# Gates divided in the exponent, q/k/v projections from rounded parts, and the orders of the engines written anew

## The chip, the core and the metric

The kernel runs on one core of one Trainium2 chip. The metric is the device time of one execution in microseconds (us), lower is better.

## What is computed

`x` has 32 batches of 256 tokens by 256 features, all float32. With `cond` a vector per batch:

```
y  = x * (1 + sigmoid(W2 silu(W1 cond)))            # the Haar transform and back is a scaling by the gate
q, k, v = y Wq', y Wk', y Wv' + biases, rotated      # 16 heads of 16
x1 = x + rotated_back(softmax(q k' / 4) v) Wo' + bo
f, i = sigmoid(x1 Wf' + bf), sigmoid(x1 Wi' + bi)
fn, in_ = f / (f + i + 1e-8), i / (f + i + 1e-8)
L  = cumsum over tokens of log(fn + 1e-8)
hidden = cumsum(exp(L_last - L_before) * in_ * (x1 Wh' + bh)) + exp(L) * cond
logits = hidden @ gate_w; top 2 of 8 experts, weights by softmax
out = x1 + sum over the 2 experts of weight * (silu(h Wg) * (h Wu)) Wd
```

## The kernel before, in words

**Two parts.** First a pipeline over the 32 batches, then the feed-forward layer over 136 blocks of 128 sorted token rows. Between them lies a drain, in which the last batches go through the late stages.

**The pipeline.** `STAGE_NAMES` (lines 57 to 67) gives each piece of work of a batch a stage, 0 to 7. In step t each engine works on batch t minus the stage of the piece. `all_steps` (line 385) runs each engine's `step` body: steps 0 to 9 unrolled, then a hardware loop of two steps, then the rest; TensorE, ScalarE, VectorE and GpSimd stop after step 34 (`DRAIN`) and go on with a `drain` body of their own. The order of the pieces inside a step is written out by hand in each engine's `step` function: SyncE 553, GpSimd 711, ScalarE 918, VectorE 1252, TensorE 1581. Each engine does its pieces in that order, and semaphores carry what depends on another engine. `JOBS` (line 82) gives the order in which pieces take the two PSUM banks `ps_job`; a piece waits until the one two places before it has been read out.

**A batch.** SyncE loads x; ScalarE scales it by the gate (828) into `y`; TensorE makes k, q (`project`, 1443) and v (`values`, 1531) from `y` and the weights in fp32. ScalarE adds the bias (774), GpSimd rotates q and k (630 to 637), and ScalarE and VectorE split them into three bfloat16 parts (811, 816, and 1065, 1070, which show as line 1030, the helper `tt`). SyncE writes the parts to DRAM and loads them back by rows. TensorE makes scores per head twice: once for the row maxima (`max_scores`, 1502; VectorE reduces them, 1060, 16 times a batch), once turned, with the maxima subtracted (`scores`, 1484; ScalarE exponentiates, 787). Then come probabilities times values (1480), the division, rotation back on GpSimd, `Wo`, and the residual (1215).

**The gates.** TensorE projects f, i and h (1452); ScalarE applies the sigmoid (774); VectorE adds f, i and EPS into `rc` (1095) and takes two reciprocals of 128x256 (1101); GpSimd multiplies f and i by it (663, 664); ScalarE takes Ln (873); VectorE sums it by a scan (1169); ScalarE takes the exponentials (883, 884); VectorE multiplies i by the candidate (1157) and by the scaling (1176, shown as 1030), scans that (1185) and adds the decayed condition (1192). TensorE turns the result, makes logits and ranks; VectorE picks the top two and the places; GpSimd scatters the rows (706) by indirect DMA.

**Weights of the experts.** Each matrix (4 MB, four loads, line 464) is loaded as float32 and split into two fp32r parts: ScalarE rounds (835, 841), VectorE subtracts (1080, 1085, shown as 1030). The gate matrix has memory of its own, `gate_mem`, and is loaded in steps 4 to 7; the up matrix takes the memory of q, k and y, and is loaded in step 33 (`UP_STEP`). The splitting is done in the drain and at the start of the feed-forward part. There a product is three products of fp32r parts (1690, 1715).

**Memory and weights of the first projections.** `wq`, `wk`, `wv` and `y` are float32 in `stage_mem`; `project` makes 4 products of 128x128 by 128x256 each.

## Time and profile before

| | us |
|---|---|
| median of 3 runs | 1752.5 (1746.14 to 1755.05) |
| the profiled execution | 1752.91 |
| its span | 1751.0 |

The rows of the trace are quoted further below. PE is TensorE (PEld its weight loads), DVE VectorE, ACT ScalarE, POOL GpSimd, SP SyncE. Each fp32 product shows as two records in a row of the timeline or the chain (x8 is four products). "mid_mem", "stage_mem" and "att_mem" are large buffers in which many tiles lie, so that a row says the line and the shape, not the tile.

### The profile page before, as it was taken

The page shows a single profiled execution, that of the slowest core. Times are in us where ns is not written, and L with a number is a line of the kernel's source. Part 1 is how long each engine was busy: PE and PEld are TensorE (multiplying, and loading weights), DVE is VectorE, ACT ScalarE, POOL GpSimd, SP SyncE. Part 2 cuts the span into 40 slices and gives each one's busy share as a digit, 9 for nine tenths or more (in the row PEclk, how much of TensorE's full clock was granted, in tenths as well). Part 3 has the DMA queues.
Part 4 walks back from the last instruction along what each step waited for, and adds up shares of the span by engine and source line. Part 5 has one row for each costly group of instructions (what it writes and reads, how often), then busy time and mean ns, then how long its engine had stood idle before and what let it go on. Part 6 is the DMA issues. An engine that isn't in the chain of part 4 may idle for free.

```text
span 1751.0 us, 38901 instructions
## 1 busy us (share of the span) xinstructions
PE 1585.5 (91%) x10530; PEld 1249.5 (71%) x10531; DVE 1426.1 (81%) x2915; ACT 1157.7 (66%) x1947; POOL 964.4 (55%) x844
## 2 busy tenths in 40 slices
PE   3889999999999999999998845999999999999997
PEld 3467776767676777677676634888888888888886
DVE  3678999999999999999999686777777777777775
ACT  2467787878787878888887772555555555555554
POOL 3475887777777878787876451333333333333333
PEclk8799999999999999999999876999999999999998
DMA  5455444444434353535354233333333333333332
GB/s 166 118 145 140 132 142 116 132 124 120 127 114 135 108 141 106 149 106 148 107 146 147 98 116 99 57 58 54 58 53 55 56 56 56 56 56 56 56 56 34
DMA packets 144485, 174.83 MB, mean 100 GB/s; under 512 B 18096, under 2 KB 128944, under 8 KB 139440
## 3 DMA queue, kind: packets, MB, share of 16 engines
q1 hardware_dynamic: 118128, 137.94, 28.3%
q0 software_dynamic: 25728, 35.67, 11.7%
q8 instruction: 28, 0.46, 0.1%
q10 hardware_dynamic: 576, 0.56, 0.1%
q14 instruction: 25, 0.20, 0.0%
HBM read 102.98 MB, written 70.59 MB: 99 GB/s over the span
## 4 chain that ended last, share of the span: by engine, by line
PE 55%; DVE 21%; issue 8%; ACT 3%; DMA 1%; DVEq 1%; POOL 0%; POOLq 0%; ACTq 0%; SPq 0%
PE ps_st L1690 11%; PE ps_st L1715 11%; PE ps_job L1727 7%; DVE mx L1060 6%; PE ps_job L1452 5%; PE ps_job L1731 4%; PE ps_sm L1706 3%; PE ps_job L1480 3%; PE ps_job L1539 3%; DVE mid_mem L1030 3%; DVE mid_mem L1185 2%; PE ps_sm L1517 2%; PE ps_st L1498 2%; PE ps_sm L1699 2%; DVE stage_mem L1030 2%
## 5 line engine op out<-in xcount | busy, mean ns | idle before, releaser
L747 POOL DMA_INDIRECT out_rows<-ysb,xb x136 | 212.0, 1559 | 472.4 <-DVE ysb L1397 412.9
L1060 DVE TENSOR_REDUCE mx<-ps_sm 128x2 f32<-128x512 f32 x512 | 335.7, 683 | 31.8 <-PE ps_sm L1517 31.3
L999 ACT CAST wd_parts<-wd_all 128x1024 fp32r x136 | 142.6, 1048 | 289.6 <-PE ps_job L1731 289.4
L1030 DVE TENSOR_TENSOR wd_parts<-wd_all,wd_parts 128x1024 fp32r<-128x1024 f32 x136 | 166.7, 1226 | 183.8 <-ACT wd_parts L999 183.4
L787 ACT ACTIVATE att_mem<-ps_st 128x1024 f32<-128x1024 f32 x256 | 264.3, 1034 | 3.1 <-PE ps_st L1498 2.1
L1715 PE MATMUL ps_st<-wu_high,xb_T 128*128 x544 | 203.8, 415 | 0.0
L1690 PE MATMUL ps_st<-wg_high,xb_T 128*128 x544 | 194.0, 397 | 6.2 <-issue 4.9
L1517 PE MATMUL ps_sm<-scores_mem 96*128 96x256 bf16 x1024 | 187.5, 280 | 11.9 <-DVE mx L1060 6.9
L630 POOL TENSOR_TENSOR mid_mem<-stage_mem 128x512 f32<-128x512 f32 x64 | 86.1, 1345 | 166.8 <-ACT stage_mem L774 166.5
L1452 PE MATMUL ps_job<-mid_mem 128*128 128x256 f32 x736 | 177.1, 383 | 0.0
L706 POOL DMA_INDIRECT sorted_rows<-hrow,slots x128 | 128.9, 1007 | 82.0 <-DVE slots L1250 42.8
L1498 PE MATMUL ps_st<-scores_mem 98*128 98x256 bf16 x1024 | 157.6, 277 | 0.8 <-ACT att_mem L787 0.8
L1480 PE MATMUL ps_job<-att_mem 128*32 128x256 f32 x2048 | 139.4, 390 | 20.9 <-ACT att_mem L787 20.8
L1452 PEld LDWEIGHTS ps_job<-mid_mem 128*128 128x128 f32 x736 | 132.4, 190 | 28.0 <-issue 12.3
L1727 PE MATMUL ps_job<-wd_parts,gu_T 128*128 128x512 f32 x544 | 146.7, 391 | 2.2 <-ACT gu_T L1020 2.2
L1517 PEld LDWEIGHTS ps_sm<-scores_mem 96*128 96x128 bf16 x1024 | 92.1, 99 | 70.0 <-DVE mx L1060 34.8
L1452 PE MATMUL ps_job<-stage_mem 128*128 128x256 f32 x512 | 126.5, 392 | 12.3 <-ACT stage_mem L828 11.3
L774 ACT ACTIVATE stage_mem<-ps_job,small_sb 128x256 f32<-128x256 f32 x128 | 53.6, 470 | 111.2 <-PE ps_job L1452 111.2
L1690 PEld LDWEIGHTS ps_st<-wg_high,xb_T 128*128 128x128 f32 x544 | 103.2, 190 | 26.7 <-issue 8.3
L1452 PEld LDWEIGHTS ps_job<-stage_mem 128*128 128x128 f32 x512 | 100.2, 197 | 27.7 <-ACT stage_mem L828 9.9
L1727 PEld LDWEIGHTS ps_job<-wd_parts,gu_T 128*128 128x128 f32 x544 | 102.1, 188 | 24.8 <-ACT gu_T L1020 2.4
L1498 PEld LDWEIGHTS ps_st<-scores_mem 98*128 98x128 bf16 x1024 | 95.8, 98 | 28.0 <-issue 12.4
(206 smaller groups left out, 3840.6 us busy)
## 6 DMA issues: line engine op xcount, KB each, us to landing
scores_mem<-k_parts SPq DMA_DIRECT2D x384, 64.0 KB, 2.4
xb<-sorted_rows SPq DMA_DIRECT2D x136, 136.0 KB, 2.1
k_parts<-stage_mem SPq DMA_DIRECT2D x32, 384.0 KB
q_parts<-stage_mem SPq DMA_DIRECT2D x32, 384.0 KB
scores_mem<-q_parts SPq DMA_DIRECT2D x32, 384.0 KB, 5.0
stage_mem<-in_xT SPq DMA_DIRECT2D x32, 256.0 KB, 2.8
scores_mem<-q_parts SPq DMA_DIRECT2D x32, 256.0 KB, 5.4
mid_mem<-in_xT SPq DMA_DIRECT2D x32, 256.0 KB, 2.7
```

Source lines behind the costliest of these rows:

```text
L747: pool.indirect_dma_start(out=out, out_offset=bass.IndirectOffsetOnAxis(ap=xb[:, n.par, ROW_ID:ROW_ID + 1].bitcast(U32), axis=0), in_=ysb[ ...
L787: act.activation(probs[:, at:at + 2], ps_st[u % 2][:], ACT.Exp, scale=SCALE).then_inc(a_exp.sem, 1)
L999: act.copy(wd_parts[:, :, 0], wd_all[:, bass.ds(column, 2 * FF)].rearrange("p (k d) -> p k d", k=4)).then_inc(f_wh.sem, 1)
L1030: return v.tensor_tensor(o, a, b, op)
L1060: v.tensor_reduce(mx[:, :, h], ps_sm[h % 2][:], AX.X, ALU.max).then_inc(v_max.sem, 1)
L1452: last = pe_.matmul(bank_of(name, b)[:, c * NT:c * NT + NT], w[:, k, c * P:c * P + P], x(b)[:, k], start=(k == 0), stop=(k == 1))
L1480: last = pe_.matmul(bank[f"pv{g}"][32 * j:32 * j + 32, 0:NT], v_aug[:, b.par, NH * k + h], probs[:, h % 8, k], start=(k == 0), stop=(k == 1))
L1498: last = pe_.matmul(ps_st[u % 2][:, n, k], k_rows[0:SCORE_ROWS, b.par, h, k * P:k * P + P], q_rows[0:SCORE_ROWS, b.par, h], start=True, st ...
L1517: last = pe_.matmul(ps_sm[h % 2][:, c], q_rows[0:SPLIT_ROWS, b.par, h, c * P:c * P + P], k_rows[0:SPLIT_ROWS, b.par, h], start=True, stop= ...
L1690: last = pe_.matmul(ps_g[n_g.par % 2], xb_T[:, n_g.par % 2, part, k], w[:, bass.ds(at + k * FF, FF)], start=(k == 0 and n == 0), stop=(k = ...
L1715: last = pe_.matmul(ps_u[n_g.par % 2], xb_T[:, n_g.par % 2, part, k], w[:, bass.ds(at + k * FF, FF)], start=(k == 0 and n == 0), stop=(k = ...
L1727: pe_.matmul(ps_y[n_d.par % 2][:, 0:2 * D], gu_T[:, 0, k], wd_parts[:, k].rearrange("p x d -> p (x d)"), start=(k == 0), stop=False)
```

## The change

1. The gates: VectorE adds f, i and EPS as before (now `gate_total`), and adds `EPS * gate_total` to f in a second instruction. The two reciprocals and GpSimd's two products go. ScalarE takes the Ln of both; the scan sums `Ln(f') - Ln(total)`; GpSimd adds the total's logarithm to the sum, one instruction, and the exponential of that gives a scaling in which i is divided too.
2. q, k and v: the weights are rounded once at the start (ScalarE) with their rest (VectorE); each step VectorE makes `y_low` in two instructions; a projection is 12 products in fp32r instead of 4 in fp32.
3. `y`, `y_low` and the split weights lie where `gate_mem` is, so the gate matrix is loaded in step 33, ahead of the up matrix, in the same queue.
4. The stages (9 instead of 8), `JOBS` and the orders of all five engines are new. In the drain, VectorE rotates the last batch's outputs and adds its total instead of GpSimd. VectorE's splitting of expert weights: before, four gate pieces and one up piece in the drain; after, two gate pieces in the drain, then two gate pieces and one up piece after the tables, and three up pieces in the first block.
5. The last load of down weights is moved ahead of the writes of pad rows.

```diff
@@ STAGE_NAMES and JOBS
-    "ld_x y",
-    "k q sk1 sq1 sk2 sq2 a_k a_q ck0 cq0 ck1 cq1 g_k g_q",
...
+    "ld_x",
+    "k q yl sk1 sq1 sk2 y a_k a_q ck0 cq0 ck1 cq1 g_k g_q",
...
-JOBS = ["pv2", "i", "f", "k", "mt", None, "v", "q", "pv3", "rank", "tr0", "tr1", "h", "pv0", "hid", "lg",
-        "aro", "x1", "pv1", "wo"]
+JOBS = ["pv2", "f", "i", "pv3", "k", "q", "v", "mt", "tr0", "tr1", "hid", "rank", "x1", None, "pv0", "h",
+        "aro", "wo", "pv1", "lg"]
@@ SyncE
+                load_residual(n("ld_res"))
                 load_max(n("ld_mx"))
                 load_keys(n("ld_k1"), 1)
-                load_residual(n("ld_res"))
+                store_x1(n("st_x1"))
                 load_x(n("ld_x"))
...
-                if s.i is None and 4 <= s.offset < 4 + PARTS:
-                    load_experts(gate_mem, w_gate, s.offset - 4, gate_w_in)
                 if s.i is None and s.offset == UP_STEP:
...
+                    for n in range(PARTS):
+                        load_experts(gate_mem, w_gate, n, gate_w_in)
                     for n in range(PARTS):
                         load_experts(stage_mem, w_up, n, up_w_in)
...
+            load_experts(wd_all, w_down, PARTS - 1, down_w_in)
             sp.wait_ge(ends_ready, 1)
             for e in range(PAD_HALF):
...
-            load_experts(wd_all, w_down, PARTS - 1, down_w_in)
@@ GpSimd
-            def normal_gates(d):
+            def with_total(d):
                 if d.there:
-                    pool.wait_ge(v_rc.sem, v_rc.of(d))
-                    pool.tensor_tensor(fg[:], fg[:], rc[:], ALU.mult)
-                    pool.tensor_tensor(ig[:], ig[:], rc[:], ALU.mult).then_inc(g_gate.sem, 1)
+                    pool.wait_ge(v_cum.sem, v_cum.of(d))
+                    pool.tensor_tensor(gate_total[:], lc[:, :, 0:NT], gate_total[:], ALU.add).then_inc(g_gate.sem, 1)
...
+                scatter(n("scat"))
                 rope_k(n("g_k"))
-                normal_gates(n("gates"))
                 rope_q(n("g_q"))
                 rope_outputs(n("g_o"))
-                scatter(n("scat"))
+                with_total(n("gates"))
                 rope_values(n("g_v"))
@@ ScalarE
-                    act.activation(lr[:], fg[:], ACT.Ln, bias=eps_sb[:, 0:1]).then_inc(a_ln.sem, 1)
+                    act.activation(lr[:], fg[:], ACT.Ln)
+                    act.activation(gate_total[:], gate_total[:], ACT.Ln).then_inc(a_ln.sem, 1)
...
+            act.wait_ge(consts_in, CONSTS)
+            act.copy(w_high_all[:], w_in[:]).then_inc(qkv_high, 1)
@@ VectorE
+            v.wait_ge(qkv_high, 1)
+            tt(w_low_all[:], w_in[:], w_high_all[:].bitcast(F32), ALU.subtract).then_inc(qkv_low, 1)
...
+            def inputs_rest(y_):
+                if y_.there:
+
+                    v.wait_ge(v_y.sem, v_y.of(y_))
+                    for k in range(2):
+                        last = v.scalar_tensor_tensor(out=y_low[:, y_.par, k], in0=x_in[:, k], scalar=g1[:, k, bass.ds(y_.index, 1)],
+                                                      in1=y[:, y_.par, k].bitcast(F32), op0=ALU.mult, op1=ALU.subtract)
...
-            def reciprocal(d, k):
+            def raised_forget(d):
...
-                    v.reciprocal(rc[:, k], rc[:, k]).then_inc(v_rc.sem, 1)
+                    v.scalar_tensor_tensor(out=fg[:], in0=gate_total[:], scalar=EPS, in1=fg[:],
+                                           op0=ALU.mult, op1=ALU.add).then_inc(v_raised.sem, 1)
...
-                        last = v.tensor_tensor_scan(lc[:, k, 1:NT + 1], ones_row[:], lr[:, k], 0.0, ALU.mult, ALU.add)
+                        last = v.tensor_tensor_scan(lc[:, k, 1:NT + 1], lr[:, k], gate_total[:, k], 0.0, ALU.add, ALU.subtract)
@@ VectorE, after the tables and in the first block
-            up_low(1)
-            up_low(2)
+            gate_low(2)
+            gate_low(3)
+            up_low(0)
...
                     if n_x.i is None and n_x.offset == 0:
+                        up_low(1)
+                        up_low(2)
                         up_low(3)
@@ VectorE's drain
+            def last_rope_outputs():
...
+                tt(t1[:], flat, ro[:, 0], ALU.mult).then_inc(v_steps, 1)
+                tt(t2[:], flat, ro[:, 1], ALU.mult).then_inc(v_steps, 1)
...
+                tt(to[:, :, 0], t1v[:, :, :, 0], t1v[:, :, :, 1], ALU.add).then_inc(v_steps, 1)
...
+                tt(to[:, :, 1], t2v[:, :, :, 0], t2v[:, :, :, 1], ALU.add).then_inc(g_o.sem, 1)
...
             def drain():
+                places(last(4))
+                take_logits(last(3))
+                top_two(last(3))
                 scaled_info(last(2))
...
-                gate_low(0)
                 normalise(last(0), 0)
                 normalise(last(0), 1)
-                gate_low(1)
+                last_rope_outputs()
...
@@ TensorE
+            def project_inputs(s, name, n):
...
+                    products = ((w_high[n], y), (w_high[n], y_low), (w_low[n], y))
+                    for c in range(2):
+                        for k in range(2):
+                            for at, (w, x) in enumerate(products):
+                                last = pe_.matmul(bank[name][:, c * NT:c * NT + NT], w[:, k, c * P:c * P + P], x[:, b.par, k],
+                                                  start=(k == 0 and at == 0), stop=(k == 1 and at == 2))
```

The orders of a step after the change, by the names of `STAGE_NAMES` (aex is `shares`, with the sigmoid; rm and ms are the row maxima and their scores; hm, hs, hf make `hid`):

```
VectorE  sq2 places lgc top rm11 rm12 yl hm hs hf rm13 gsum gsum1 rm14 rm15 mxs vlin mxr rm0 norm0 rm1 rm2
         norm1 rm3 rm4 ranks rm5 rm6 sk1 rm7 sq1 cum info rm8 sk2 rm9 resid rm10
TensorE  ms12 st7 pv2 f i ms13 ms14 pv3 k q ms15 v mt ms0 tr0 ms1 ms2 tr1 hid st0 ms3 ms4 st1 rank ms5 x1
         ms6 st2 ms7 st3 pv0 h ms8 ms9 aro st4 st5 wo ms10 pv1 st6 lg ms11
ScalarE  ov1 exp6 y exp7 ov2 aex a_f a_i ov3 a_k a_q ln ck0 a_hid exp0 exp1 a_x1 cq0 exp2 ck1 ov0 exp3 a_at
         cq1 exp4 exp5 dec
```

## Rows read from the trace of the kernel before

**Rows 1.** The page, busy time of each engine over the span
```profile
PE 1585.5 (91%) x10530; PEld 1249.5 (71%) x10531; DVE 1426.1 (81%) x2915; ACT 1157.7 (66%) x1947; POOL 964.4 (55%) x844
```

**Rows 2.** Windows, ten steps, then the drain: PE, PEld, DVE, ACT, POOL busy, PEclk, DMA, GB/s
```profile
570.00:868.00 298.00, 277.11 (x2186) 209.99 (x2183) 287.59 (x601) 240.15 (x391) 233.15 (x221) 1.00 0.45 125
...
1020.00:1050.00 30.00, 13.85 (x60) 11.02 (x60) 24.42 (x62) 19.84 (x27) 17.05 (x17) 0.67 0.42 159
```

**Rows 3.** Groups by line and shape, VectorE, the same ten steps (busy, mean | idle)
```profile
L1060 DVE TENSOR_REDUCE mx<-ps_sm 128x2 f32<-128x512 f32 x161 | 105.8, 683 | 5.3 <-PE ps_sm L1517 5.3
...
L1101 DVE RECIPROCAL mid_mem<-mid_mem 128x256 f32<-128x256 f32 x20 | 33.4, 1706 | 0.0
...
L1185 DVE TENSOR_TENSOR_SCAN mid_mem<-ones_row,mid_mem 128x256 f32<-128x256 f32 x20 | 20.9, 1084 | 1.1 <-DVE mid_mem L1030 1.0
...
L1030 DVE TENSOR_TENSOR mid_mem<-mid_mem 128x512 f32<-128x512 f32 x10 | 15.7, 1567 | 0.0
...
L1169 DVE TENSOR_TENSOR_SCAN mid_mem<-ones_row,mid_mem 128x256 f32<-128x256 f32 x20 | 12.6, 672 | 0.0
...
L1192 DVE SCALAR_TENSOR_TENSOR mid_mem<-mid_mem,small_sb 128x256 f32<-128x256 f32 x20 | 8.8, 482 | 0.5
...
L1095 DVE SCALAR_TENSOR_TENSOR mid_mem<-mid_mem 128x512 f32<-128x512 f32 x10 | 6.8, 683 | 0.0
```

**Rows 4.** Groups by line and shape, ScalarE and GpSimd, the same ten steps
```profile
L873 ACT ACT_TABLE_LOAD x10 | 12.8, 1283 | 0.2
...
L873 ACT ACTIVATE mid_mem<-mid_mem,eps_sb 128x512 f32<-128x512 f32 x10 | 7.2, 722 | 0.1
...
L630 POOL TENSOR_TENSOR mid_mem<-stage_mem 128x512 f32<-128x512 f32 x20 | 27.4, 1372 | 33.6 <-ACT stage_mem L774 33.6
...
L664 POOL TENSOR_TENSOR mid_mem<-mid_mem 128x512 f32<-128x512 f32 x11 | 13.9, 1268 | 0.0
```

**Rows 5.** The chain: start, time, instruction; four products in fp32, four in fp32r
```profile
626.43 1.73 PE ps_job L1452 x8
...
1084.18 0.47 PE ps_job L1731 x4
```

**Rows 6.** Timeline of the SP queue: start, length; maxima and weights
```profile
113.58 1.15 SPq L541 DMA_DIRECT2D scores_mem<-mx_rows  x2
...
180.31 0.46 SPq L464 DMA_DIRECT2D gate_mem<-in_w_gate  x1
...
266.89 1.18 SPq L541 DMA_DIRECT2D scores_mem<-mx_rows  x2
...
956.39 1.91 SPq L464 DMA_DIRECT2D stage_mem<-in_w_up  x4
...
980.06 1.14 SPq L541 DMA_DIRECT2D scores_mem<-mx_rows  x2
```

**Rows 7.** Line 464, the four loads of up weights: from issue to landing
```profile
DMA to landing us min/median/max: 5.1/8.1/11.1
```

**Rows 8.** Timeline, first step: weights' first use
```profile
16.94 3.75 PE L1452 MATMUL ps_job<-stage_mem 128*128 128x256 f32 x8 [1.82 <-ACT stage_mem L828]
```

**Rows 9.** Timeline of the drain, VectorE, GpSimd and ScalarE
```profile
1008.68 3.37 DVE L1101 RECIPROCAL mid_mem<-mid_mem 128x256 f32<-128x256 f32 x2
...
1012.19 3.37 DVE L1030 TENSOR_TENSOR wg_low<-gate_mem,wg_high 128x2048 fp32r<-128x2048 f32 x1
...
1016.88 3.25 POOL L630 TENSOR_TENSOR mid_mem<-att_mem,mid_mem 128x512 f32<-128x512 f32 x1 [0.21 <-DVE att_mem L1030]
...
1044.26 1.88 ACT L841 CAST wu_high<-stage_mem 128x2048 fp32r<-128x2048 f32 x1
```

**Rows 10.** The chain and the timeline, where the last stage begins
```profile
1061.70 7.45 DMA sorted_rows<-hrow,slots
...
1074.34 2.28 DVE L1030 TENSOR_TENSOR wu_low<-stage_mem,wu_high 128x2048 fp32r<-128x2048 f32 x1
...
1077.66 0.77 PE L1715 MATMUL ps_st<-wu_high,xb_T 128*128 x1
```

265 lines of the change are left out of this document (151 added, 114 removed), and 14 rows, old and new, of the table STAGE_NAMES.

## The prediction

> **What bounds the kernel now.** I read the page first for shares: TensorE is busy for 91% of the span, VectorE for 81% [rows 1]. This mixes stages, so I cut it. In ten steps of the pipeline, 298.0 us long, so 29.80 us a step, VectorE is busy for 287.59 us, TensorE for 277.11, ScalarE for 240.15 and GpSimd for 233.15 [rows 2]. A step of VectorE is 28.76 us of work and 1.04 us of gaps; half of the gaps, 5.3 us in ten steps, are waits of the row maxima for TensorE [rows 3]. So the pipeline is bound by VectorE's in-order work, with TensorE 1 us a step behind it. In the feed-forward part nothing is changed but its start.
>
> The sum is made against the profiled execution, 1752.91 us, of which the span is 1751.0. The median of the runs shown, 1752.5, is 0.4 us less.
>
> **The steady step, VectorE.** Two reciprocals of 1.706 us go, 3.41 us a step [rows 3]. The second instruction on the sum has the shape and kind of line 1095, 0.68 us; the two that make the rest of y have those of line 1192, 0.48 each, 0.96 together [rows 3]. The new scan of two tensors is priced at the present one's 0.67, since that has two inputs in SBUF too (line 1169). Net: -3.41 + 0.68 + 0.96 = -1.77 us a step.
>
> What instructions with two SBUF inputs cost beside GpSimd is the unknown. The product at line 1176 (shown as 1030, mid_mem from mid_mem) takes 1.567 us where the same shape takes 0.683 in line 1095, so 0.88 more; the scan of line 1185 takes 1.084 where line 1169 takes 0.672 [rows 3]. GpSimd is busy for 78% of the step and its instructions of this size take 1.27 us [rows 2, 4]. The three new instructions can thus each cost between 0 and 1.27 us more, and the new order may put the old ones at better or worse places: the two groups above hold 0.88 + 2 x 0.41 = 1.7 us a step that could go, or come a second time. Most groups of rows 3 stand near their short form, and GpSimd has one instruction of 1.27 us less to do [rows 4], so I take +0.2. The step becomes 29.80 - 1.77 + 0.2 = 28.2 us.
>
> **The steady step, the others.** TensorE: four fp32 products of 256 columns take 1.73 us, four fp32r products of 256 columns 0.47, so 0.118 each [rows 5]. A projection goes from 1.73 to 12 x 0.118 = 1.41, and three of them give 0.96 us back. TensorE's 27.7 us then become 26.8, under 28.2. ScalarE has one Ln more, 0.72 us, and in the new order sigmoid, Ln and exponential follow each other once a step where before there were four table loads, so a load of 1.28 us less [rows 4]; 24.0 becomes 23.5, and costs nothing, as VectorE and TensorE hide it. If they did not, it would be 0.6 us to the good. GpSimd's two products become one, which now waits for the scan; queued behind it is only the rotation of v, needed in the next step. The scattering stands first and waits for the places, which VectorE makes at the head of its step; behind it wait the rotations of k and q, whose input comes later anyway. GpSimd's idle time, 6.5 us a step, 3.4 of it waits for ScalarE's k and q [rows 2, 4], covers both waits; without that cover they would hold q and k back, and so the next step's scores.
>
> TensorE's order against that of weight loads is the place where a rule speaks against the change. The rows show 0.118 us from product to product with all 128 rows in use, little above the stream of 256 columns, so a weight load lies beside the product before it [rows 5]. The Trainium skill says otherwise (TensorE: Matmul & The Clock Gate, Part 3: Packing small matmuls): a weight load overlaps with running products only when it goes to other rows of the array. By it each of the 36 products would pay for its load as well; the sum by the rows has it at nothing, and this case's trace speaks for the rows.
>
> How many steps: the reciprocals are in steps 5 to 34, and step 34 is no longer bound by VectorE; 29 steps at -1.6 us are **-46 us**. Bounds: at 27.2 us a step (the stretched groups half relieved, TensorE just hiding) -75; at 29.3 (waits for TensorE take two thirds) -15.
>
> **Weights loaded last.** From the maxima of step 5 to those of step 10 it takes 153.31 us, which is 4.3 more than five steps of 29.80, and three of the four gate loads, the last at 180.31, lie there, ahead of keys in the same queue [rows 6]. Some of it is the pipeline filling, so between 0 and 4.3: I take **-3**. In step 33 the queue now gets 8 MB at once instead of 4. The four up loads are issued within 1.9 us and the slowest takes 11.1 us from issue to landing [rows 6, 7], so four are in after some 12 us and eight after 22 to 25; the next transfer that matters, the maxima of the last batch, is issued 23.7 us behind the first of them [rows 6], 22 with the shorter step. It just fits: 0, and up to +5. The residual of the next batch is issued behind the loads too, but is needed at the end of its step.
>
> **The start.** ScalarE must round 128x1536 words and VectorE subtract them: three quarters of 1.88 and of 2.28 us [rows 9, 10], 1.4 and 1.7, and y_low another 0.9, before the first product, at 16.94 us [rows 8]; the first projection takes 3.75 us there, at the half clock, and 12 short products would take 2 x 1.41 = 2.8. That is 1.4 + 1.7 + 0.9 - 0.9 = 3.1, less what overlaps: **+2**, between 0 and 5.
>
> **The drain.** It is a chain over all engines; VectorE is busy for 24.4 of 30 us in it and the clock of TensorE stands at 0.67 [rows 2]. Off VectorE: two pairs of reciprocals, 3.37 each, for two sums of 0.68, -5.4; three pieces of splitting of 2.28 (five before, one of them 3.37 beside GpSimd, now two), -6.8; off GpSimd the last rotation, of which the first product alone took 3.25 us beside VectorE, for some 2.3 us on VectorE, -3 [rows 9, 10]. On it: one more batch's logits, top two and places, 3.3 us by their rows of 0.15 to 0.6, the second Ln 0.72 and the total's 0.68, for GpSimd's two products of 1.27. That is about -14 if all lies on the path, 0 if other engines fill the gaps; the engines take turns there, so I take two thirds, **-9**.
>
> **The feed-forward's start.** Before, the last scatter landed 7.45 us after its issue, together with the last load of down weights, and the first product with up weights began at 1077.66, after one piece of splitting [rows 10]. Now the load comes earlier, -4 us, but three pieces stand in place of one before that product, +4.6, and one more stands behind the tables, beside the scatter, at nothing. **+0.5**, between -4 and +7.
>
> **Sum:** -46 - 3 + 2 - 9 + 0.5 = -55.5, so 1752.9 - 55.5 = 1697.4 us; I say **1698**.
>
> **Rivals.** (1) *The new order also takes the stretched instructions out of GpSimd's way*, and the step falls until TensorE stops it, at about 27.0 us: another -35, 1663. For it: rows 3 hold 1.7 us of stretch. Against: VectorE has three more such instructions. 0.12.
>
> (2) *Waits for TensorE take what VectorE frees.* TensorE was 1 us behind, and would be 1.4 behind; two in-order queues that wait on each other rarely both run full. Half to two thirds lost, step 29.0 to 29.3: 1721 to 1745. 0.13.
>
> (3) *VectorE against GpSimd, the slower side.* The reciprocals had one SBUF input and ran beside GpSimd; what replaces them has two. If each of the three new instructions is stretched like line 1176, by 0.88, that is +2.6 against -1.77, and 29 x 0.9 - 9.5 = +16: 1769. It decides from 0.6 us each on. For it: the row of 1.567. Against: others in rows 3 run at their short time. The Trainium skill has the rule for it (SBUF — State Buffer, Who interferes with whom): an instruction of VectorE with two SBUF inputs and one of GpSimd that reads SBUF exclude each other for the whole instruction. By that rule the stretch is a whole wait, and the trace's 0.88 under GpSimd's 1.27 agrees. 0.06.
>
> (4) *TensorE becomes the bound*, or the products do not do what they say (more than one pass each). If a product with its load costs 0.23 us (the stream and a load one after the other, two times 0.118), a projection takes 2.8, TensorE's step 27.7 + 3.1 = 30.8, and the sum is 29 x 1.0 - 9.5 = +20: 1772. It decides from 0.20 us a product on ((5.2 + 2.1) / 36). Against: rows 5. 0.04.
>
> My own case has 0.65; its own range is 1678 to 1718. The range for 8 in 10 takes in most of (1) and of (2): 1665 to 1735. About 0.5% (8.8 us) is what a measurement of this kernel can tell from no change: faster 0.88 (mine, 1 and nearly all of 2), same 0.05 (the rest of 2, some of 3 and 4), slower 0.07.
>
> **What would show it.** Ten steps of the new loop should last 280 to 284 us, with VectorE busy for 270 to 273 and three table loads a step; the twelve products of a projection 1.4 us in the chain; a reciprocal of 128x256 nowhere. The product at line 1176 and the new instructions tell of (1) and (3); VectorE's idle before the row maxima, over 1.5 us a step, of (2). A step of 29 us or more, or a hole of over 5 us before the last batch's scores while the expert weights land, would make the prediction wrong.

## The result and the profile after

The changed kernel takes 1727.0 us (median of 4 runs, 1726.8 to 1728.8), the kernel before 1750.2 us beside it: ratio 0.987, 95% interval 0.984 to 0.990. It is faster by 23 us where 54.5 were forecast (1752.5 - 1698). 1727 lies in the stated range of 1665 to 1735, but outside the 1678 to 1718 of the forecast's own case, and both signs came that it had named as making it wrong: a step of 29 us or more (29.43), and a hole of over 5 us before the last batch's scores (5.06). The profiled execution took 1728.84 us with a span of 1727.0, 24.0 us less than the span of before. The page and the windows, ten steps of the loop (as [rows 1, 2]):

```profile
PE 1577.5 (91%) x10914; PEld 1244.7 (72%) x10915; DVE 1391.9 (81%) x2953; ACT 1141.0 (66%) x1949; POOL 920.7 (53%) x807
...
588.76:883.01 294.25, 276.87 (x2301) 208.54 (x2302) 279.58 (x611) 235.37 (x390) 222.58 (x211) 1.00 0.48 126
```

A step takes 29.43 us where it took 29.80 (forecast 28.2). VectorE is busy for 27.96 us of it, 0.8 less than before and not 1.6 less; its gaps (time in which it waits) grew from 1.04 to 1.47 us. TensorE's busy time, 27.7 us, is what it was. VectorE's groups in these ten steps (busy, mean ns of one | idle before), to be read against [rows 3]:

```profile
L1083 DVE TENSOR_REDUCE mx<-ps_sm 128x2 f32<-128x512 f32 x161 | 105.9, 684 | 2.8 <-PE ps_sm L1590 2.7
...
L1051 DVE TENSOR_TENSOR mid_mem<-stage_mem 128x512 f32<-128x512 f32 x10 | 17.6, 1757 | 0.0
...
L1218 DVE TENSOR_TENSOR_SCAN mid_mem<-ones_row,mid_mem 128x256 f32<-128x256 f32 x20 | 12.7, 679 | 0.3
...
L1202 DVE TENSOR_TENSOR_SCAN mid_mem<-mid_mem 128x256 f32<-128x256 f32 x20 | 12.6, 669 | 0.0
...
L1258 DVE CAST mx_split<-mx 128x32 bf16<-128x32 f32 x10 | 11.8, 1185 | 0.3
...
L1248 DVE SCALAR_TENSOR_TENSOR mid_mem<-ps_job,small_sb,mid_mem 128x256 f32<-128x256 f32 x20 | 8.8, 479 | 4.3 <-PE ps_job L1508 4.3
...
L1100 DVE SCALAR_TENSOR_TENSOR y_low<-stage_mem,g,y 128x256 fp32r<-128x256 f32 x20 | 8.7, 477 | 0.0
...
L1051 DVE TENSOR_TENSOR mid_mem<-mid_mem 128x512 f32<-128x512 f32 x10 | 7.0, 700 | 0.0
...
L1133 DVE SCALAR_TENSOR_TENSOR mid_mem<-mid_mem 128x512 f32<-128x512 f32 x10 | 6.9, 692 | 0.3
```

The reciprocals of 128x256 are gone. What came is as priced: the second instruction on the sum (line 1133) 0.69 us, the two of the inputs' rest (line 1100) 0.48 each. A group is called stretched here when its instructions take longer than the same shape takes elsewhere; the groups stretched before have come free: the product mid_mem from mid_mem 0.70 where it took 1.57, the scan of the recurrence (now line 1218) 0.68 where it took 1.08. But two others are long: the key's first remainder (mid_mem from stage_mem) 1.76, before 0.69, and the **cast of the maxima** (line 1258), a 128x32 copy, 1.19, before 0.18. The two in the kernel before, in the stretch of [rows 3]:

```profile
L1030 DVE TENSOR_TENSOR mid_mem<-stage_mem 128x512 f32<-128x512 f32 x10 | 6.9, 692 | 0.0
...
L1225 DVE CAST mx_split<-mx 128x32 bf16<-128x32 f32 x10 | 1.8, 181 | 0.3
```

The timeline shows why the cast is long (VectorE's cast, and GpSimd's product beside it):

```profile
645.42 1.18 DVE L1258 CAST mx_split<-mx 128x32 bf16<-128x32 f32 x1
...
645.29 1.27 POOL L652 TENSOR_TENSOR mid_mem<-stage_mem 128x512 f32<-128x512 f32 x1
```

The cast was issued at 645.42 and ended at 646.60; GpSimd's product of 1.27 us ended at 646.56. It ended with that product, and it stands ahead of the maxima's transfer. ScalarE's table loads are three a step, as forecast (before, four):

```profile
L805 ACT ACT_TABLE_LOAD x10 | 12.8, 1283 | 0.2
...
L891 ACT ACT_TABLE_LOAD x10 | 12.8, 1283 | 0.2
...
L918 ACT ACT_TABLE_LOAD x10 | 12.8, 1283 | 0.2
```

Outside the loop, the queue of maxima and weights (as [rows 6]), the first scores of the last batch and the first product with up weights:

```profile
66.66 1.26 SPq L563 DMA_DIRECT2D scores_mem<-mx_rows  x2
...
119.70 1.15 SPq L563 DMA_DIRECT2D scores_mem<-mx_rows  x2
...
265.05 1.18 SPq L563 DMA_DIRECT2D scores_mem<-mx_rows  x2
...
946.92 2.06 SPq L486 DMA_DIRECT2D gate_mem<-in_w_gate  x4
...
949.02 2.18 SPq L486 DMA_DIRECT2D stage_mem<-in_w_up  x4
...
965.82 1.14 SPq L563 DMA_DIRECT2D scores_mem<-mx_rows  x2
...
973.18 1.89 PE L1571 MATMUL ps_st<-scores_mem 98*128 98x256 bf16 x8 [5.06 <-DMA scores_mem<-mx_rows]
...
1052.39 0.76 PE L1789 MATMUL ps_st<-wu_high,xb_T 128*128 x1 [3.25 <-DVE wu_low L1051]
```

From these marks the 24.0 us can be added up, before against after. To the maxima of step 3: 61.7 and 66.7, 5.0 later. From there to step 5: 51.9 and 53.0, 1.1 more. Steps 5 to 10: 153.3 and 145.4, 8.0 less. From there to the last batch's maxima: 713.2 and 700.8, 12.4 less. From those to the first product with up weights: 97.6 and 86.6, 11.0 less. The rest: 673.3 and 674.6, 1.3 more. 5.0 + 1.1 - 8.0 - 12.4 - 11.0 + 1.3 = -24.0. Inside the fifth entry is a hole: the last maxima, issued 18.9 us behind the first of eight 1 MB loads, let TensorE wait 5.06 us.

### The profile page after: what moved, and what is told of

It is laid out like the page before. It is cut to its first block, busy times and chain, and to the rows that moved or that the text cites. A ratio compares the mean times of both kernels' runs of the same rounds, so it can differ in the third digit from the quotient of the medians.

```text
span 1727.0 us, 39643 instructions
## 1 busy us (share of the span) xinstructions
PE 1577.5 (91%) x10914; PEld 1244.7 (72%) x10915; DVE 1391.9 (81%) x2953; ACT 1141.0 (66%) x1949; POOL 920.7 (53%) x807
## 4 chain that ended last, share of the span: by engine, by line
PE 50%; DVE 24%; issue 11%; DMA 4%; ACT 1%; DVEq 1%; SPq 1%; POOL 1%; POOLq 0%; ACTq 0%
PE ps_st L1764 11%; PE ps_st L1789 11%; PE ps_job L1801 7%; DVE mx L1083 6%; PE ps_job L1508 5%; PE ps_job L1805 4%; PE ps_sm L1780 3%; DMA scores_mem<-mx_rows 3%; DVE stage_mem L1051 2%; DVE mid_mem L1051 2%; PE ps_st L1571 2%; DVE mx_split L1258 2%; PE ps_sm L1773 2%; PE ps_job L1553 1%; DVE mid_mem L1218 1%
## 5 line engine op out<-in xcount | busy, mean ns | idle before, releaser
L805 ACT ACTIVATE att_mem<-ps_st 128x1024 f32<-128x1024 f32 x256 | 256.2, 1027 | 16.6 <-PE ps_st L1571 13.4
L1590 PE MATMUL ps_sm<-scores_mem 96*128 96x256 bf16 x1024 | 179.6, 281 | 13.4 <-DMA scores_mem<-q_parts 6.6
L726 POOL DMA_INDIRECT sorted_rows<-hrow,slots x128 | 135.2, 1057 | 100.6 <-DVE slots L1283 61.3
L1508 PE MATMUL ps_job<-mid_mem 128*128 128x256 f32 x728 | 173.3, 387 | 0.0
L1571 PEld LDWEIGHTS ps_st<-scores_mem 98*128 98x128 bf16 x1024 | 92.4, 99 | 63.8 <-issue 29.2
L1590 PEld LDWEIGHTS ps_sm<-scores_mem 96*128 96x128 bf16 x1024 | 87.4, 101 | 60.9 <-DVE mx L1083 23.1
L1789 PEld LDWEIGHTS ps_st<-wu_high,xb_T 128*128 128x128 f32 x544 | 102.6, 189 | 21.3 <-issue 3.6
L1764 PE MATMUL ps_st<-wg_low,xb_T 128*128 x272 | 107.9, 397 | 0.0
L1789 PE MATMUL ps_st<-wu_low,xb_T 128*128 x272 | 106.3, 391 | 0.0
```

The source lines that it names most:

```text
L805: act.activation(probs[:, at:at + 2], ps_st[u % 2][:], ACT.Exp, scale=SCALE).then_inc(a_exp.sem, 1)
L1508: last = pe_.matmul(bank_of(name, b)[:, c * NT:c * NT + NT], w[:, k, c * P:c * P + P], x(b)[:, k], start=(k == 0), stop=(k == 1))
L1571: last = pe_.matmul(ps_st[u % 2][:, n, k], k_rows[0:SCORE_ROWS, b.par, h, k * P:k * P + P], q_rows[0:SCORE_ROWS, b.par, h], start=True, st ...
L1590: last = pe_.matmul(ps_sm[h % 2][:, c], q_rows[0:SPLIT_ROWS, b.par, h, c * P:c * P + P], k_rows[0:SPLIT_ROWS, b.par, h], start=True, stop= ...
L1764: last = pe_.matmul(ps_g[n_g.par % 2], xb_T[:, n_g.par % 2, part, k], w[:, bass.ds(at + k * FF, FF)], start=(k == 0 and n == 0), stop=(k = ...
L1789: last = pe_.matmul(ps_u[n_g.par % 2], xb_T[:, n_g.par % 2, part, k], w[:, bass.ds(at + k * FF, FF)], start=(k == 0 and n == 0), stop=(k = ...
```

## The experiments

Four questions: does VectorE's work set the step; do its waits for GpSimd; what do the parts bring alone; and what is the least a step can take. "The changed kernel" is 1727.0 us and 29.43 us a step. A step is a tenth of the time between two issues of maxima that are ten apart in the trace, and busy times are those of such ten steps. The edits are printed shortened, with "..." or a comment where code is left out. Several runs leave out work that the result needs; they show what that work costs, not a kernel to use.

### Less VectorE work

```diff
-for k in range(2):
-    last = v.scalar_tensor_tensor(out=y_low[:, y_.par, k], ...)
+v.scalar_tensor_tensor(out=y_low[:, y_.par, 0, 0:8], ...)
```

> Starts from the changed kernel (1727.0 us). Left out: the rounding remainder of the inputs; VectorE computes 8 of its 512 columns a batch and the rest stays zero, so some 0.75 us of VectorE's work a step is gone while TensorE still does all 12 products. Theory A (VectorE sets the step, and got only half of its relief because other instructions of it now wait for GpSimd): the step falls by most of it, 29.43 to 28.7 to 28.8 us, 18 to 22 us over the 29 steps, total 1705 to 1710. Theory B (the freed time goes into waits for TensorE and for the maxima's transfer): VectorE's busy time falls by 0.75 a step and its idle time rises by as much, the step stays within 0.2 us of 29.43, total 1721 to 1728.

1725.0 us, 29.29 us a step. VectorE's busy time fell by 0.59 us a step, the step by 0.14.

```profile
585.51:878.39 292.88, 276.85 (x2301) 208.54 (x2302) 273.65 (x601) 235.37 (x391) 218.58 (x211) 1.00 0.49 127
...
L1084 DVE TENSOR_REDUCE mx<-ps_sm 128x2 f32<-128x512 f32 x161 | 106.7, 684 | 7.2 <-PE ps_sm L1589 7.2
```

The wait of the row maxima for TensorE grew from 2.8 to 7.2 us in ten steps: theory B. This piece of VectorE's work is worth a quarter of its length here.

### The cast in another form

```diff
-v.tensor_copy(mx_split[:, :, 0], mx[:])
+v.tensor_reduce(mx_split[:, :, 0], mx[:].unsqueeze(3), AX.X, ALU.max)
```

> Starts from the changed kernel. The cast of the 128x32 maxima to bf16 (1185 ns in the steady steps, 181 ns before the change) is written as a reduction over an axis of one element, the same numbers. Theory A1 (it is the form of the instruction, a copy, that made it wait for GpSimd's running instruction): it takes 0.2 us, VectorE's busy time falls by 1.0 us a step, and since it stands ahead of the maxima's transfer the step falls by 0.5 to 1.0, total 1698 to 1713. Theory A2 (any VectorE instruction that reads and writes SBUF there waits): it still takes about 1.2 us or the next one does, total 1725 to 1729. Theory B (TensorE and the transfer bound the step): the instruction may be short but the total stays within 6 us of 1727.

1718.45 us, 29.06 us a step: 8.6 us less, between the numbers of A1 and of A2. The groups:

```profile
L1202 DVE TENSOR_TENSOR_SCAN mid_mem<-mid_mem 128x256 f32<-128x256 f32 x20 | 20.5, 1064 | 0.0
...
L1051 DVE TENSOR_TENSOR mx_split<-mx,mx_split 128x32 bf16<-128x32 f32 x10 | 9.7, 975 | 0.3
...
L1051 DVE TENSOR_TENSOR mid_mem<-stage_mem 128x512 f32<-128x512 f32 x10 | 6.8, 684 | 0.0
...
L1258 DVE TENSOR_REDUCE mx_split<-mx 128x32 bf16<-128x32 f32 x10 | 1.9, 186 | 0.3
```

The cast as a reduction takes 0.19 us, and GpSimd's product was running beside it as before (in one step the reduction stands at 637.12 to 637.31, the product at 636.99 to 638.27), so the form made the cast wait. Then the next instruction, the subtraction with two SBUF inputs, waits instead (0.98, in the changed kernel 0.19), the key's remainder is free again (0.68) and the gates' scan is not (1.06, in the changed kernel 0.67). VectorE's busy time fell by 0.4 us a step only. The waits move.

### The eight loads behind the last maxima

```diff
 load_max(m):
     ... mx_rows[NH * part:NH * part + NH, :]) ...
+    if m.i is None and m.offset == NB - 1:
+        the eight load_experts of gate and up weights
```

> Starts from the changed kernel. The eight 1 MB loads of the gate and up weights are issued behind the last batch's maxima instead of a step earlier. Theory C (they delay the last maxima's landing, 6.75 us instead of 1.85, and open a hole of 5 us): the landing is back at about 1.9 us, the last batch's scores start 5 us earlier, and the drain and the total are 4 to 6 us shorter, 1721 to 1723. Rival (the weights are then late for their rounding in the drain, or the residual's load queues behind them): the hole goes but ScalarE waits for the weights at the drain, total 1725 to 1732.

1724.2 us, the span 5.0 less. The last maxima, issued at 963.76, take 2.1 us to land (median of the two transfers) and not 6.3; the row answers to the one at 973.18 above:

```profile
966.87 1.05 PE L1572 MATMUL ps_st<-scores_mem 98*128 98x256 bf16 x8 [1.27 <-DMA scores_mem<-mx_rows]
```

TensorE waits 1.27 us and not 5.06, 3.8 less. ScalarE did not wait for the weights in the drain, so the rival did not come. The hole was the loads'. The median fell by 2.8 us.

### A lighter GpSimd

Left out: all but 8 columns of the second product of each rotation.

```diff
-pool.tensor_tensor(t2[:], x, tables[:, 1], ALU.mult)
+pool.tensor_tensor(t2[:, 0:8], x[:, 0:8], tables[:, 1, 0:8], ALU.mult)
```

> Starts from the changed kernel. Left out: of GpSimd's second product of each rotation all but 8 of 512 columns, four instructions of 1.27 us a step, some 4.5 of GpSimd's 22.3 us. VectorE's own instructions are unchanged. Theory A (VectorE is stretched by waiting for GpSimd's instructions, some 3.7 us a step): VectorE's busy time falls by 0.8 to 1.5 us a step and the step with it, to 28.2 to 28.8, total 1690 to 1710. Theory B (VectorE is not what bounds the step): VectorE's busy time falls but the step by less than 0.3, total 1718 to 1727; if GpSimd's results were what others wait for, the step falls without VectorE's busy time falling.

1699.6 us, 28.39 us a step:

```profile
569.76:853.69 283.93, 275.03 (x2301) 208.53 (x2302) 257.56 (x611) 231.26 (x391) 170.07 (x211) 1.00 0.50 131
...
L1084 DVE TENSOR_REDUCE mx<-ps_sm 128x2 f32<-128x512 f32 x161 | 106.8, 685 | 12.2 <-PE ps_sm L1591 12.1
```

VectorE, whose own work is untouched, is busy for 25.8 us a step and not 28.0: 2.2 us a step of the changed kernel's VectorE time was waiting for these GpSimd instructions: theory A, with more than its 0.8 to 1.5. But the step fell by 1.04 only, and VectorE now waits 1.2 us a step for TensorE. The chain of these ten steps, next to the changed kernel's, by engine and line (the line breaks off in the view itself):

```profile
by line: issue 23.6%; DVE mx L1083 13.8%; PE ps_job L1508 6.7%; DMA scores_mem<-mx_rows 6.3%; DVE stage_mem L1051 5.5%; DVE mid_mem L1051 4.9%; DVE mx_split L1258 4.1%; DVE y_low L1100 3.0%; DVE mid_mem L1190 2.8%; DVE mid_mem L1218 2.5%; D
...
by line: PE ps_job L1509 26.0%; PE ps_job L1554 14.2%; PE ps_st L1572 12.8%; PE ps_sm L1591 10.8%; PE ps_job L1526 10.8%; DMA scores_mem<-mx_rows 6.5%; DVE mx L1084 4.2%; PE ps_job L1539 3.1%; PE ps_job L1652 2.8%; issue 2.5%; SPq L563 2.0%
```

In the changed kernel the entries that can be read give VectorE 36.6% and "issue" 23.6%; with the light GpSimd four fifths are TensorE (80.5%), and 6.5% is the transfer of the maxima.

### The parts alone, and less TensorE work

```diff
-products = ((w_high[n], y), (w_high[n], y_low), (w_low[n], y))
+products = ((w_high[n], y), (w_high[n], y_low))
```

> Starts from the changed kernel. Left out: the product of the weights' low part in queries, keys and values, 8 products a batch instead of 12 for... each of the three, 12 TensorE instructions less a step, some 1.4 us of TensorE's 27.7 us (0.118 us each). VectorE is untouched. Theory A (VectorE with its waits for GpSimd sets the step): the step falls by less than 0.3 us, total 1718 to 1727. Theory B (TensorE and the turns between the two engines set it): the step falls by 0.5 to 1.4 us, total 1686 to 1713.

1739.35 us, 12 more with less work, which neither theory had. The steps alternate between 29.2 and 30.6 us. One new wait stands out, the maxima's turning waiting for VectorE, up to 3.4 us at a time:

```profile
595.83:890.00 294.17, 265.62 (x2156) 198.31 (x2157) 273.55 (x603) 228.68 (x383) 218.48 (x207) 0.97 0.48 124
...
PE ps_job L1639 <- DVE mx_split L1051: 22.8, 9, 3.4
```

In the changed kernel this wait is 8.8 us in ten steps. Ahead of the maxima one instruction is longer, the second on the sum (1.25, in the changed kernel 0.69), but VectorE's busy time as a whole is not (27.8 us a step). The other thing that changed is TensorE's clock: granted at 0.97 in this stretch, 1.00 in the changed kernel. TensorE's busy time fell by 0.8 us a step only (26.9), where leaving out the same products brings 1.4 at a granted clock of 1.00 (further below), so about 0.6 us of each step is the clock. Whether the waits lowered the clock or the clock made the waits, no run here separates.

The gates alone, in the order of the kernel before (the edits of the change in its functions; the sum with the scan is put last in GpSimd's step):

```diff
-normal_gates(n("gates"))
 ...
 rope_values(n("g_v"))
+with_total(n("gates"))
```

> Starts from the kernel before (1750 us), its orders kept. Only the gates are divided in the exponent: the reciprocals (3.41 us a step) go from VectorE, one product of 0.69 us comes, Ln twice on ScalarE, one sum on GpSimd in place of two products, put behind the values' rotation. Theory A (VectorE's own work is what counts): 2.5 us less of VectorE a step bring 1.5 to 2.5 us of step, total 1675 to 1705, below the changed kernel's. Theory B (below some 29.4 us something else holds the step, and the old order is stretched as much): the step falls to 29.0 to 29.6 us, total 1725 to 1745. Rival: the sum that now waits for the scan delays the decays and the recurrence, total 1750 or more.

1908.3 us, 158 more than before; a step takes 35.8 us (570.92 to 929.33 are ten; the window shown ends just before), with VectorE busy for 24.7:

```profile
570.92:928.00 357.08, 300.72 (x2176) 226.98 (x2177) 247.00 (x589) 243.57 (x399) 210.95 (x210) 0.93 0.39 104
...
POOL mid_mem L630 <- ACT stage_mem L773: 102.7, 20, 10.5
...
ACT mid_mem L883 <- POOL mid_mem L663: 64.4, 10, 6.5
```

It is the rival, far larger than I gave it: the decays stand first in ScalarE's step and wait 6.4 us for GpSimd's sum, everything of ScalarE's is queued behind them, and GpSimd then waits 10.3 us a step for ScalarE's k and q. TensorE's clock fell as well (granted 0.93, before 1.00): its busy time is 30.1 us a step for the work that took 27.7. The edit saves 4 us of VectorE's busy time a step; only with an order made for it is it a gain.

The products alone, in the order of before (the rest of the inputs ahead of maximum 12, gate weights loaded with the up weights):

```diff
-project(s, "k", wk, y_of, v_y)
+project_inputs(s, "k", 1)
 (q and v alike)
+inputs_rest(n("yl"))
```

> Starts from the kernel before, its orders kept. Only the three projections are made of rounded parts (12 products in 1.4 us instead of 8 passes in 1.7 to 1.9) and the gate weights are loaded with the up weights. VectorE gets 0.95 us more a step and the reciprocals stay. Theory A (VectorE sets the step): the step grows by 0.7 to 1.2 us, plus 2 us at the start and 5 us at the last maxima, total 1775 to 1795. Theory B (TensorE and the turns count as much): TensorE's saving of about 1.3 us a step offsets it, the step stays within 0.3 of 29.8 and the total is 1745 to 1762.

1798.3 us, a step 31.5: theory A's direction, above its range. One group stands out:

```profile
L1089 DVE SCALAR_TENSOR_TENSOR y_low<-stage_mem,g,y 128x256 fp32r<-128x256 f32 x20 | 33.7, 1723 | 0.0
```

The two instructions take 1.72 us each, and 0.48 in the changed kernel. This is rival (3) of the forecast, 1.25 us an instruction, a whole GpSimd product: it is real, at this place; in the changed kernel's order the same instructions run at their short time (0.48). The step grew by less than their 2.5 us of waiting and 0.95 of work, because other groups came free (the scan of the recurrence 0.68, before 1.08).

### Attempts at steering the waits

Five edits together: the reduction, the loads, the rounding of weights ahead in the start, a gate piece in a gap of the drain, and a maximum moved ahead of the key's remainder.

```diff
-first_rest(n("sk1"), ...)
 row_max(n("rm7"), 7)
+first_rest(n("sk1"), ...)
```

> Starts from the changed kernel, which is 1727 us. Five edits together: the maxima's cast as a reduction (brought 8.5 us alone), the eight loads behind the last maxima (brought 3), the weights' high and low parts made before the gate's second layer is through (start 2 to 4 us earlier), one piece of the gate weights' low part moved into a gap of the drain of 2.3 us (2 us at the feed-forward start), and one maximum moved ahead of the key's first remainder, so that a maximum and not that subtraction meets GpSimd's instruction. If they add up: 1707 to 1712. If the waits for GpSimd only move on to other instructions: 1712 to 1719.

1720.95 us, 29.22 us a step, 2.5 us more than the reduction alone and above both ranges. The start gained nothing (maxima of step 3 at 66.85 and not 66.66).

Then GpSimd was held back, so that its second product does not meet the cast:

```diff
 pool.tensor_tensor(t1[:], x, tables[:, 0], ALU.mult)
+pool.wait_ge(v_mx.sem, v_mx.of(m))     # in the key's rotation only
 pool.tensor_tensor(t2[:], x, tables[:, 1], ALU.mult)
```

> Starts from the changed kernel; no work is left out. GpSimd waits, between the two products of the key's rotation, until VectorE has split the maxima; so its second product (1.27 us) starts some 0.6 us later and the cast of the maxima does not meet it. Theory A (the cast's 1185 ns is waiting for that product, and VectorE's time ahead of the maxima's transfer is step time): the cast takes 0.2 us, VectorE's busy time falls by up to 1.0 us a step, the step by 0.4 to 1.0, total 1698 to 1716. Theory A2 (the waits move on to the next instruction that reads two operands from SBUF): the cast is short but another is longer, the step falls by less than 0.4, total 1716 to 1727. Rival (GpSimd's later results hold the keys): total above 1730.

1740.1 us, 29.83 us a step. The groups and the waits:

```profile
L1260 DVE CAST mx_split<-mx 128x32 bf16<-128x32 f32 x10 | 1.8, 181 | 0.3
...
L1204 DVE TENSOR_TENSOR_SCAN mid_mem<-mid_mem 128x256 f32<-128x256 f32 x20 | 23.1, 1195 | 0.0
...
PE ps_job L1540 <- POOL att_mem L699: 11.4, 10, 1.4
...
DVE mid_mem L1250 <- PE ps_job L1510: 6.8, 10, 0.9
```

The cast is short, 0.18 us, but the gates' scans now wait (1.20, in the changed kernel 0.67), and GpSimd's own products beside them are longer too (in one step 1.83 and 1.72 beside VectorE's remainders, where 1.27 is their short time), so VectorE is hardly freer (27.7 us a step); and the rotated outputs come late, TensorE waits 1.1 us a step for them. That is A2's mechanism, and the rival's total, though it is the outputs that come late and not the keys.

The same with a second such wait for the key's first remainder, in the outputs' rotation:

```diff
-products(o_norm..., ro)
+products(o_norm..., ro, v_k1, b)
```

> As the run that yields for the maxima, and GpSimd also waits, between the two products of the outputs' rotation, until VectorE has done the key's first remainder (1757 ns in the steady steps, 692 before the change). Theory A: both are short, VectorE's busy time is about 26 us a step, the step falls to 28.3 to 28.7 us, total 1693 to 1706. Theory A2 (the waits only move): VectorE's busy time is 27 or more. Rival (the outputs' rotation, later by up to 2 us, delays the residual): waits for TensorE's wo product grow and the step stays at 29.0 to 29.8, total 1715 to 1740.

1746.1 us, 29.92 us a step, VectorE busy for 28.0, TensorE's wait for the outputs 1.2 us: A2 and the rival, somewhat above the rival's range.

The combination without its two doubtful edits, the moved maximum and the weights rounded ahead in the start:

> Starts from the changed kernel. The maxima's cast as a reduction (alone 1718.5), the eight loads behind the last maxima (alone 1724.2 of 1727.0) and a piece of the gate weights' low part in a gap of the drain; without the moved maximum and the moved start. If it was the moved maximum that cost the combination its gain: 1711 to 1716, steps of 29.06 us. If the loads and the piece gain nothing beside the cast: 1717 to 1720.

1715.2 us, steps of 29.07: the moved maximum had cost 0.16 us a step.

Then, from this version, TensorE makes a product for a row maximum ahead of the first scores:

```diff
-scores(s, 0)
 max_scores(s, 3)
+scores(s, 0)
```

> Starts from the version with the maxima's cast as a reduction and the mended ends (1715.2 us, 29.06 us a step). On TensorE the first batch of scores, which waits 0.5 us a step for the maxima's transfer, changes places with the next product for a row maximum, for which VectorE waits 0.3 us a step. If VectorE's waits inside this circle are step time: VectorE's wait goes and the step falls by 0.2 to 0.5 us, total 1701 to 1710. If the time only goes to another wait: 1713 to 1718.

1715.0 us, steps of 29.05, no difference. TensorE's wait for the transfer fell from 5.2 to 1.9 us in ten steps and VectorE's for the maxima from 2.7 to 0, but ScalarE's exponentials were waited for instead (2.4 us in ten steps), and VectorE's busy time grew by 2.6 us in ten. The time only moved.

### Where the floor is

Less TensorE work, and then less VectorE work, in the kernel with the light GpSimd (edits as above):

> Starts from the run with GpSimd's second products nearly left out (1699.6 us, 28.39 us a step, its chain nearly all TensorE). Left out as well: the product of the weights' low part, 1.4 us of TensorE a step. If TensorE's work in series and the 4 us from the last maximum to the first scores are the floor of 28.4 us: the step falls by 1.0 to 1.4 us to 27.0 to 27.4, total 1659 to 1672. If the step is set by a rotation of waits and not by TensorE: it falls by less than 0.5 or grows, as when the same product was left out of the changed kernel.

1669.7 us, 27.2 us a step.

> Starts from the same run with the light GpSimd (1699.6 us). Left out as well: VectorE's remainder of the inputs, 0.75 us of VectorE a step. If TensorE is the floor there: the step stays within 0.15 us of 28.39, total 1693 to 1700. If VectorE still counts: 27.6 to 28.1, total 1677 to 1692.

1699.9 us, 28.39 us a step, to 0.01 the same as without the edit. The windows of the two:

```profile
584.44:856.58 272.14, 260.81 (x2178) 194.16 (x2178) 258.73 (x610) 231.05 (x391) 170.37 (x211) 1.00 0.52 137
...
569.88:853.75 283.87, 274.98 (x2301) 208.51 (x2302) 251.08 (x601) 231.12 (x391) 168.12 (x211) 1.00 0.49 131
```

1.4 us of TensorE's work is worth 1.2 us of step there, and 0.65 us of VectorE's nothing: **TensorE is the floor** in the kernel with the light GpSimd. The step is TensorE's busy time plus 0.9 to 1.1 us: 27.50 + 0.89 in both kernels of 28.39, 26.08 + 1.13 with two products. What the 0.9 is made of was not taken apart.

The changed kernel with fp32 projections again:

> The changed kernel with one part undone: queries, keys and values as single fp32 products of unrounded inputs, as in the kernel before; VectorE's remainder of the inputs (0.95 us a step) goes, TensorE's work grows by about 1.3 us a step (three times 1.85 us in place of 1.4). Theory A (VectorE sets the step): 29.43 falls to 28.5 to 29.1, total 1700 to 1718. Theory B (TensorE's order and floor count as much): the floor of 28.4 rises to 29.8, the step is 29.7 to 30.5, total 1735 to 1760.

1734.7 us, 29.55 us a step:

```profile
591.09:886.55 295.46, 285.69 (x2181) 209.08 (x2182) 268.32 (x591) 234.12 (x391) 222.64 (x211) 1.00 0.48 126
...
L1083 DVE TENSOR_REDUCE mx<-ps_sm 128x2 f32<-128x512 f32 x161 | 106.6, 683 | 14.9 <-PE ps_sm L1585 14.9
```

TensorE 28.57, VectorE 26.83, and VectorE waits 1.5 us a step for it: 28.57 + 0.98, which is where such a floor would lie. Neither theory's number came; that it got slower although VectorE has 1.1 us less speaks for B. So the rounded products lower TensorE's busy time by 0.9 us and raise VectorE's by 1.1, and together bring 0.12 us a step. Of the 23 us of the whole change, 7.7 are lost without them, so nearly 16 come from the gates and the new orders.

### The feed-forward's start, and the best version

```diff
 gate_low(3)
 up_low(0)
+up_low(1)
+up_low(2)
 ...
-up_low(1)      # behind the first block's turning
-up_low(2)
 up_low(3)
```

> Starts from the best version so far (1715.0 us: cast as reduction, loads behind the last maxima, a piece of gate weights in the drain's gap, maximum ahead). Two of the three pieces of the up weights' low part that VectorE makes after the first block's turning, and for which the first product with up weights waits 3.3 us, are made before it, where VectorE has been waiting for the first block for 5 us. If that wait delays the feed-forward part: first product 3 us earlier and the total 2 to 4 us less, 1711 to 1713. If the part is held by the blocks that follow (it began 11 us earlier in the changed kernel and its end came 9.7 us earlier): 1714 to 1716.

1709.6 us (1707.1 to 1711.6), ratio to before 0.976, interval 0.974 to 0.979. The first product with up weights started at 1036.04 and not at 1038.56, where it had waited 3.33 us for VectorE. The median fell by 5.4 us and the span of the profiled execution by 3.6. The clock can be a part of what goes beyond 2.5: TensorE was granted 0.90 from 1036 to 1040 us, with no gap ahead of the product, and 0.52 from 1038.5 to 1042 in the version before. This is the best version found, 17 us under the changed kernel, with nothing left out: the reduction, the eight loads behind the last maxima, one gate piece in the drain, the maximum ahead of the scores, two up pieces ahead of the first block.

## Where the prediction was right and where it failed

**VectorE's net, -1.77 us a step: right.** Each removed and added instruction has the duration it was priced at.

**What became of it.** The step as forecast was to fall by 1.57 us, and it fell by 0.37. Of the 1.2 us between, 0.78 is stretch beyond the +0.2, and 0.43 are new gaps of VectorE.

**The stretch, +0.2: wrong, the step that failed first and cost most.** It came to 0.98 us a step. The forecast reasoned that "most groups of rows 3 stand near their short form" and so gave the new order a little more stretch than the old. The old stretches did come free, 0.87 and twice 0.40, as rival (1) had it. In their place the key's remainder got 1.06 and the cast 1.00; smaller ones came at the places' small products. VectorE's busy time fell by 0.8 instead of 1.6. The run with the light GpSimd shows what these waits are: 2.2 us a step of VectorE's time. I had looked for new stretch at the three new instructions only, and it came at old ones, one of them a one-input copy that my count of "two SBUF inputs" had left out. Rival (3)'s mechanism was there too; the products alone in the old order show it at 1.25 us an instruction.

**TensorE "under 28.2": the other step that failed.** The forecast put TensorE's work at 26.8 us and nothing on top. It came out at 27.7, and no kernel here ran a step in less than its TensorE time plus 0.9. The same work of TensorE and VectorE with the light GpSimd took 28.39, and 27.7 + 0.9 is 28.6; so 28.2 was out of reach whatever VectorE did. The 0.9 alone would not have shown it: 26.8 + 0.9 is 27.7. The saving of 0.96 itself was right (0.88 by undoing it); what was wrong is the sum of rows it was taken from: TensorE's busy time of before, 27.7, cannot be compared across orders (with the fp32 products in the new order it is 28.6). Why it is that much is open.

**Between this floor and 29.43** VectorE's gaps grew, as rival (2) had it, but not at its place: its sign was over 1.5 us a step of idle time before the row maxima, and that fell to 0.28. The largest new gap, 0.43, is the residual's wait for a product of TensorE (line 1248). That freed VectorE time goes into such waits is seen in the run without the inputs' rest: of 0.59 us less VectorE work 0.14 arrived. Rival (2) was put at 29.0 to 29.3 with 0.13 and should have been the likeliest case. Its total of 1721 to 1745 holds 1727, but does not follow from its steps: 29.3 gives 1752.9 - 14.5 - 9.5 = 1729. That 1727 lies in the stated range is partly luck: the range was made from rivals (1) and (2), and most of the 1.2 us a step came by the stretch.

**GpSimd's and ScalarE's waits, nothing: right in the planned order.** There are three table loads, and GpSimd waits 1.9 us a step for the scan and 1.4 for the places, and the one new wait of another engine for GpSimd in the list of waits is ScalarE's 0.46 for rotated q or k; no run tests this by itself. In the old order the gates' part of it made the step 6 us longer.

**The ends.** Start: +2 forecast, +5.0 at the maxima of step 3, at the top of its bounds; without the rounded products it is 3.5, so most of it is something else and open. (The "half clock" of the first projection is in no row: the granted clock is 1.00 from 15 to 25 us, and only the 3.75 us in place of 1.73 speak for it.)

Steps 5 to 10: eight less, where 3 + 8 was forecast; 5 x 0.37 of it is the step. The other 6.1 are not taken apart; in the run of the products alone, which loads the gate weights late too, the surplus of 4.3 us over five steps is gone (157.5 us, five of its steps). The last two steps before the last maxima fell by 2.1 and 2.4 us, more than the 1.6 forecast, when the first stages have no batch left.

The last maxima: 0 forecast with a bound of +5; the hole is 5.06, and 3.8 of it comes back when the loads are moved. "It just fits" counted until the bytes would be in, 22 us; the first of them went out 18.9 us ahead of the maxima and not 22 (before, 23.7).

Drain and feed-forward's start: -8.5 forecast, -11.0 + 1.3 found. From the last maxima to the first product with gate weights it is 14.6 us less (94.6 to 1074.66, and 80.0 to 1045.79), with the hole in it, where -9 and -4 were forecast; so more of the drain's terms lay on the path than the two thirds taken. Which ones was not tested, and the terms listed for "about -14" add up to -12 to -13. From there to the first up product it is 3.6 more (3.0 and 6.6), where the three pieces were priced at +4.6.

**The sum.** From the maxima of step 3 to the last the forecast had -49, and -19.2 came. That is 29.8 of the 31.5 us by which the sum of -55.5 missed the -24.0; the ends, -6.5 forecast and -4.7 found, are the rest.

## What to carry to other kernels

When one engine's work is taken out, write down the next engine's busy time plus the least gap that a run shows for it (here 0.9 us, seen once the other engines were lightened), and let no forecast go below that; and take that busy time from the new order, by a run, as it can differ from the old one's (here 27.7 where 26.8 was forecast). Instructions that exclude each other across two engines are a property of the order, not of the instruction: a new order frees old ones and catches others, so price the stretch of before as staying, at any place (here 1.7 us came free and more came back elsewhere), and measure it with a run that lightens the other engine. Weights of several MB loaded in one go belong behind the last small transfer that somebody waits for.

## What was not expected of the hardware

A 128x32 fp32 to bf16 copy from SBUF to SBUF waited for GpSimd's running instruction, 1.19 us in place of 0.18; the same numbers by a reduction over an axis of one took 0.19 at the same place. The reductions of row maxima from PSUM kept their mean of 0.68 us in every kernel. The surprise was mine: the Trainium skill (SBUF — State Buffer, Who interferes with whom) tells of the exclusion between VectorE and GpSimd not for two SBUF inputs alone, but counts copies and casts among the instructions that can take part, and reductions on this chip as never doing so. The traces agree, and with the whole-instruction wait too, up to 1.25 us under GpSimd's 1.27.

Twelve fewer TensorE instructions a step made the kernel 12 us slower (1739.35 against 1727.0, with the granted clock at 0.97 in the steps), and a wait of 0.6 us added to GpSimd 13 us slower: in a pipeline of four in-order queues a lighter part need not be faster.

Products of rounded parts ran nearly as fast as the chain of before had it (0.118 us each). The chain of the kernel with the light GpSimd has 24 of them in 3.06 us, 0.128 each, with all rows in use:

```profile
649.14 3.06 PE ps_job L1526 x24
```
The rule of the Trainium skill weighed in the forecast (TensorE: Matmul & The Clock Gate, Part 3: Packing small matmuls), by which each would pay for its weight load, is not what the trace shows here: rival (4) had 0.23 us for a product that pays. The same Part of the Trainium skill also lets a load run ahead when it goes to a background weight buffer, which the forecast left out and which would fit the trace.
